# Attention block: the first step's two halves added on VectorE through the PSUM bank of the key sums, ten GpSimd additions a group in place of eleven

## The edit

GpSimd no longer adds the first step of a group. ScalarE copies one half of it into the PSUM bank of the key sums, and VectorE adds the other half into a new buffer `acc_f`. At the end of the group, VectorE adds `acc_f` onto the copied half of GpSimd's sum (`raise_acc`) before it adds the two halves. TensorE's key sums come one batch later, the two inversions move from batches 4 and 5 to batch 5 and the first batch of the next group, and the scaling moves one maximum unit later.

```diff
-COPY_BATCH, HALF_BATCH, SUM_BATCH, INV_BATCH = 2, 3, 3, 4
+FIRST_BATCH = 1
+COPY_BATCH, HALF_BATCH, SUM_BATCH, INV_BATCH = 2, 3, 4, 5
-ADDS = NP - 1
+ADDS = NP - 2
 def adds_through(s):
-    return max(s, 1)
+    return max(s - 1, 1)
...
+            acc_f = sb("acc_f", [128, 2, GQ], F32, two)
...
 # ScalarE, a buffer is free again
-                act.wait_ge(pool_added, ADDS * G + adds_through(old))
+                if old == 0:
+                    act.wait_ge(first_added, G + 1)
+                else:
+                    act.wait_ge(pool_added, ADDS * G + adds_through(old))
...
+            def copy_first(h, gg):
+                G = HG * h + gg
+                act.wait_ge(exp_done, NP * G + 1)
+                wait(act, o_normed, 2 * (G - 1))
+                nc.scalar.activation(ps[:, SUM_BANK, :], pT[:, pair_buffer(gg, 0), 1, :], ACT.Copy).then_inc(first_copied, 1)
...
-            def copy_acc(h, gg):
+            def copy_acc(h, gg, final=False):
                 act.wait_ge(pool_added, ADDS * (G + 1))
-                wait(act, o_normed, 2 * G)
+                if not final:
+                    act.wait_ge(first_added, G + 2)
...
 # GpSimd
-                wait(pool, pool_added, ADDS * G + s - 1)
-                src = acc_p[:] if s > 1 else pT[:, pair_buffer(gg, 0)]
+                wait(pool, pool_added, ADDS * G + s - 2)
+                src = acc_p[:] if s > 2 else pT[:, pair_buffer(gg, 1)]
...
 # VectorE
+            def add_first(h, gg):
+                G = HG * h + gg
+                dve.wait_ge(first_copied, G + 1)
+                nc.vector.tensor_tensor(acc_f[:, gg % 2, :], ps[:, SUM_BANK, :], pT[:, pair_buffer(gg, 0), 0, :], ALU.add
+                                        ).then_inc(first_added, 1)
+            def raise_acc(h, gg):
+                G = HG * h + gg
+                dve.wait_ge(acc_copied, G + 1)
+                dve.wait_ge(first_added, G + 1)
+                nc.vector.tensor_tensor(ps[:, SUM_BANK, :], ps[:, SUM_BANK, :], acc_f[:, gg % 2, :], ALU.add
+                                        ).then_inc(acc_raised, 1)
             def add_halves(h, gg):
-                dve.wait_ge(acc_copied, G + 1)
+                dve.wait_ge(acc_raised, G + 1)
...
                             if (k, i) == (0, 0) and not (first and gg < 2):
+                                invert(h, gg - 2, 1)
+                            if (k, i) == (0, 1) and not (first and gg < 2):
                                 normalise(h, gg - 2)
...
+                            if (k, i) == (FIRST_BATCH, 1):
+                                add_first(h, gg)
                             if (k, i) == (HALF_BATCH, 0) and not (first and gg == 0):
+                                raise_acc(h, gg - 1)
+                            if (k, i) == (HALF_BATCH, 1) and not (first and gg == 0):
                                 add_halves(h, gg - 1)
-                            if k >= INV_BATCH and i == 0 and not (first and gg == 0):
-                                invert(h, gg - 1, k - INV_BATCH)
+                            if (k, i) == (INV_BATCH, 0) and not (first and gg == 0):
+                                invert(h, gg - 1, 0)
```

More of the change, by code:

```diff
@@ L240, in attention_kernel @@
         o_stored = sem("o_stored")
+        first_copied = sem("first_copied")
+        first_added = sem("first_added")
         acc_copied = sem("acc_copied")
+        acc_raised = sem("acc_raised")
         acc_halved = sem("acc_halved")
@@ L817, in head @@
                     for k in range(NK):
+                        if k == FIRST_BATCH:
+                            copy_first(h, gg)
                         exp(h, gg, 2 * k)
@@ L838, in _ @@
             high_o(1)
-            copy_acc(HEADS - 1, HG - 1)
+            act.wait_ge(o_normed, 2 * (NGROUPS - 1))
+            copy_acc(HEADS - 1, HG - 1, final=True)
             for n in range(2, NT3):
@@ L892, in head @@
                         for n in range(2 * k - 2, 2 * k):
-                            if n > 0:
+                            if n > 1:
                                 add_pair(h, gg, n)
@@ L1097, in _ @@
             over_heads(dve, head)
+            invert(HEADS - 1, HG - 2, 1)
             normalise(HEADS - 1, HG - 2)
@@ L1100, in _ @@
             low_o(1)
+            raise_acc(HEADS - 1, HG - 1)
             add_halves(HEADS - 1, HG - 1)
```

## What the kernel has to compute

```
x = x + attention(group_norm(x), w_qkv, w_out, row_tab, col_tab)    # x: (2, 64, 48, 512)

def attention(x, ...):
    q, k, v = split(x_flat @ w_qkv)               # 8 heads of 64, 3072 positions per image
    attn = einsum('bhqd,bhkd->bhqk', q, k) * scale + rel_bias        # row table + column table
    attn = softmax(attn, axis=-1)
    out = einsum('bhqk,bhkd->bhqd', attn, v)
    return out @ w_out
```

## The kernel as it stood

| | |
|---|---|
| median of 3 runs | 3251.94 us (3251.72 to 3252.86) |
| profiled execution | 3253.56 us, span 3251.8 us |
| TensorE busy | 3136.3 us, 96% |
| VectorE busy | 2111.3 us, 65% |
| ScalarE busy | 1748.8 us, 54% |
| GpSimd busy | 2619.3 us, 81% (projection at either end included) |
| granted TensorE clock | 0.991 of full |

### Profiler output for the unedited kernel

How to read it: one execution, slowest core, us unless ns; L and a number is a source line. 1 busy time by engine, 2 the same in 40 slices (tenths; PEclk the granted TensorE clock), 3 DMA queues, 4 the chain that set the end, 5 groups by cost and what they waited for, 6 DMA issues and landing times. The chain is left out here.

```text
span 3251.8 us, 62349 instructions
## 1 busy us (share of the span) xinstructions
PE 3136.3 (96%) x21128; PEld 1966.1 (60%) x21128; DVE 2111.3 (65%) x3643; ACT 1748.8 (54%) x2163; POOL 2619.3 (81%) x1166
## 2 busy tenths in 40 slices
PE   4999969999999999999999999999999999999989
PEld 3888845555555555555555555555555555555567
DVE  6444435777777777776777777767777777766544
ACT  2333315764676467645764676457646764444421
POOL 0222228999999999999999999999999999999930
PEclk9999979999999999999999999999999999999999
DMA  5888881121212121212121212121212121312146
GB/s 222 226 226 226 234 201 28 34 52 45 59 34 52 45 59 34 52 45 61 34 52 45 59 34 52 45 61 33 53 45 59 34 52 45 109 33 63 38 162 230
DMA packets 269597, 266.10 MB, mean 82 GB/s; under 512 B 179920, under 2 KB 190288, under 8 KB 267728
## 3 DMA queue, kind: packets, MB, share of 16 engines
q1 hardware_dynamic: 269264, 261.91, 29.4%
HBM read 153.09 MB, written 108.53 MB: 80 GB/s over the span
## 5 line engine op out<-in xcount | busy, mean ns | idle before, releaser
L882 POOL TENSOR_TENSOR acc_p<-acc_p,pT 128x1024 f32<-128x1024 f32 x864 | 2063.4, 2388 | 83.8 <-ACT pT L784 2.4
L1016 DVE CUSTOM_DVE_ANT_0 junk<-ps,bias 128x1024 bf16<-128x1024 f32 x1152 | 1409.5, 1224 | 740.7 <-PE ps L594 726.7
L784 ACT ACTIVATE pT<-ps 128x1024 f32<-128x1024 f32 x1152 | 1125.4, 1029 | 839.6 <-PE ps L639 820.9
L658 PE MATMUL ps<-pT,v_sb 128*64 128x512 f32 x4608 | 1115.8, 605 | 0.0
L639 PE MATMUL ps<-q_rows,rows 63*128 63x256 f32 x4608 | 917.2, 279 | 0.0
L628 PE MATMUL ps<-q_hi,k_st 64*128 64x512 f32 x2304 | 908.6, 394 | 8.2 <-DMA q_rows<-neg_max 7.6
L630 PE MATMUL ps<-q_hi,k_st 64*128 64x512 f32 x2304 | 911.9, 396 | 0.0
L632 PE MATMUL ps<-q_rows,k_st 64*128 64x512 f32 x2304 | 897.9, 390 | 0.0
L639 PEld LDWEIGHTS ps<-q_rows,rows 63*128 63x128 f32 x4608 | 863.8, 187 | 14.7
L594 PEld LDWEIGHTS ps<-k_max,q_hi 64*128 64x128 f32 x2304 | 299.5, 185 | 479.7 <-DVE maxes L1016 394.0
L594 PE MATMUL ps<-k_max,q_hi 64*128 64x512 f32 x2304 | 538.3, 448 | 40.8 <-DMA k_max<-k_scratch 19.0
(11 more groups left out here) (67 smaller groups left out, 2096.2 us busy)
## 6 DMA issues: line engine op xcount, KB each, us to landing
q_scratch<-qk_stage SPq DMA_DIRECT2D x96, 256.0 KB, 4.0
k_scratch<-qk_stage SPq DMA_DIRECT2D x96, 256.0 KB, 4.2
q_hi<-q_scratch SPq DMA_DIRECT2D x192, 128.0 KB, 2.8
k_st<-k_scratch SPq DMA_DIRECT2D x48, 512.0 KB, 3.9
rows_scratch<-pieces SPq DMA_DIRECT2D x80, 224.0 KB, 4.1
rows<-rows_scratch SPq DMA_DIRECT2D x40, 448.0 KB, 4.9
x_sb<-in_xT SPq DMA_DIRECT2D x8, 1536.0 KB, 10.6
v_scratch<-v_stage SPq DMA_DIRECT2D x48, 256.0 KB, 4.0
```

The lines of the kernel that those rows point to most:

```text
L658: mm = nc.tensor.matmul(ps_o[half * D:(half + 1) * D, :], v_sb[:, j, :], pT[:, pair_buffer(at, s), half, :], start=(s == 0), stop=(s == NP ...
L784: nc.scalar.activation(pT[:, pair_buffer(gg, s)], ps[:, bank:bank + 2, :], ACT.Exp).then_inc(exp_done, 1)
L882: nc.gpsimd.tensor_tensor(dst[:], src, pT[:, pair_buffer(gg, s)], ALU.add).then_inc(pool_added, 1)
L1016: nc.vector.tensor_tensor_reduce(out=junk[:, c, :], in0=banks.rearrange("p a n -> p (a n)"), in1=bias[:, (odd + gl // HG) % 2, cb - c + NC ...
```

## On the chip

Faster: a run takes 0.82% less time than it did.

The changed kernel takes 3225.72 us (median of 4 runs, 3223.36 to 3229.81) against 3251.83 us of the kernel before in the same runs: ratio 0.9918, 95% interval 0.9903 to 0.9933, some 26 us less. The profiled execution has a span of 3223.9 us, against 3251.8 us.

The account below looks back on a forecast made before the run. The prediction took GpSimd's additions (27.1 us a group) and TensorE (about 26.9 us) to share the limit in the middle. From 3252 us it took 10 for the end and about 1 for the steady part: 3241 us, range 3226 to 3257.

Parts of the forecast that it names:

- GpSimd and TensorE share the limit: Middle of the kernel: GpSimd's additions take 27.1 us a group, TensorE alone about 26.9 us, hardly quicker.
- The forecast's 0.1 us a group: Steady part: with ten GpSimd additions TensorE holds the group at about 26.9 us; 96 x 0.1, at most 10 us gained.
- VectorE would pay 5 to 10 us: Steady part: two new additions and the moved scaling start the next unit late, costing 0.05 to 0.1 us a group.
- the steady part: The groups before the end: at most 10 us gained, 5 to 10 us paid by VectorE, about -1 us in sum.
- the end gains about 10 us: Last group: without GpSimd's backlog nearly all waits of ScalarE's exp (6.5 us) and TensorE (up to 5.8 us) go.
- the longest stand: End of the kernel: TensorE stands up to 5.8 us before the last key sums, until the last half-sum arrives.

## Looking back

### Why the direction was right and the gain too small

The forecast was 3241 us, with a range of 3226 to 3257 us; measured were 3225.72 us.

**The main cause is GpSimd's eleventh addition.** With it, GpSimd ran about 10 us behind in the last head (the last addition of a group began 14.4 us behind the end of the exp that it adds, against 3.8 us in the changed kernel) and set the time there and at the end. With one addition less on GpSimd and nothing else changed, the kernel before took 3227.98 us against 3252.29 us. With an idle eleventh addition put back, the changed kernel took 3253.15 us.

**That GpSimd and TensorE share the limit: right, but for one stretch only.** The forecast took the rate of the middle, 11 x 2.46 = 27.1 us a group against TensorE's 26.9, for all 96 groups. In the last head, which is written out and not looped, additions of the same length were 0.14 us apart and not 0.08, 2.52 us each, 27.75 us a group: 8 groups lost 0.8 us each, 6.4 us, which the forecast had not in its sum. With this head run as a further turn of GpSimd's loop, it took 27.10 us a group, and the kernel before got 6.8 us faster. The error was to take one window's spacing for the whole run. The first head has the same wide gaps, but begins without a backlog, and there was slack: ScalarE comes to copy the half-sum only 8.2 us into the next group. TensorE's periods stayed at 26.93 us until the backlog was about 8 us.

The forecast's 0.1 us a group came partly by luck. It divided 1000 us by 444 maximum units and got 27.03 us a group, but the changed kernel, with groups of 26.93 us, has 445 units in the same window. The count is too coarse, and the window holds one of the two long periods that every kernel has. From start to start, the groups before the last head got 6.6 / 84 = 0.08 us shorter.

**That VectorE would pay 5 to 10 us: wrong.** This is the step that failed in the steady part, which was put at about -1 us and was -6.6 us before the last head. The forecast compared the idle time before one unit (0.71 us) with the length of the moved scaling (0.87 us) and took the overlap for lost TensorE time. But between a reduced unit and TensorE's next need of the two banks lies slack. Without the two additions and the copy the changed kernel took 3224.84 us, 0.9 us less than the whole change and inside the scatter, and the changed kernel's groups run at 26.93 us. Its trace shows the slack: the unit behind the scaling still waits 0.22 us for TensorE. The old places of the moved pieces (key sums, half-sum addition, inversion, scaling) were the worse ones. With ten additions in the old order the groups before the last head still lose 5.6 us beyond 26.93 each; in the new order with the additions 0.6 us, and without them 1.5 us. Which of the pieces it was is not shown.

The moves alone, with eleven additions, brought nothing (3251.76 us against 3252.29): the groups before the last head lost 6.8 us as before. In these groups either cause alone is enough to lose most of the 5 to 6 us, so a sum of two separate gains misses them. The moves did help where the backlog was short: in the 23 groups between the two long periods, the first of which gives GpSimd time to catch up, the moves alone lose 0.4 us and the kernel before 1.8 us. Which unit is late in each group under each cause was not followed one by one.

**That the end gains about 10 us: right in kind, near in size.** The last two periods became 9.4 us shorter and the projection 2.9 us, 12.3 together. The forecast read the waits rightly, ScalarE's exp for buffers that GpSimd still had to read and TensorE for the last half-sums, but not that part of the longest stand (5.8 us) was program order: ScalarE's rounding (1.89 us) and VectorE's subtraction (2.29 us) came ahead of the half-sum addition. Nor had it the clock: TensorE's granted clock fell to half during its stands at the end, and it worked 7.8 us at that level before and 3.5 us in the changed kernel; an estimate from these two numbers is about 2 us of the gain.

Without VectorE's price the forecast's own terms, 10 us for the steady part and 10 for the end, give 3232 us. The last head, 6.4 us, is what was missing from them. That all three then add up to the measured time is partly chance, since the first term was 6.6 us and the second 12.3. By profiled spans 6.6 + 6.4 + 12.3 = 25.3 us lie behind the second group's end, and 2.6 us before it, where kernels scatter by 6 us.

**The chain of the end, changed kernel** (start, duration, what):

```profile
3089.43 2.42 POOLq L115
...
3091.94 0.61 ACT ps L829
...
3092.58 0.71 DVE ps L1069
...
3096.39 1.69 DVE ps L1083 x2
...
3099.03 121.65 PE ps L723 x528
```

It still runs through GpSimd's last addition, but now TensorE has stood only 0.9 us for it, because the first projection tile, from 3082 to 3093 us, covers the rest. What stays is a chain of inversion and scaling in which TensorE waits 4.3 us, as before. The new addition in PSUM, 0.71 us, lies on this chain.

### What to carry to other kernels

When an engine off the matmul path runs back to back, follow its backlog through the whole run: the loss shows where the slack before its next reader is used up and at the end, not where the backlog builds up. Read its rate (length plus gap) in each stretch, looped and written-out code apart. A moved piece costs only what it takes beyond the slack to the next use of its buffer, so look for the wait of the engine it should hold up, not for the idle time before one unit. And when two causes delay the same groups, undo both before you call either harmless.

### What the runs showed of the hardware

**Code in a loop and written out.** GpSimd's additions of 2.38 us follow each other after 0.08 us in the loop and 0.14 us in the written-out heads. The same head, moved into the loop, went from the one gap to the other. The Trainium skill, Runtime: NRT & Kernel Launch, section on instruction fetch mechanics, says that a taken branch whose target lies outside the fetched window stops the engine for a fetch, and names this as one reason to unroll. The traces have stands that would fit it: where one two-head turn of the loop ends and the next begins, TensorE stands 2.35 and 2.27 us in the kernel before for nothing that the profile shows; that it is the fetch, no run shows. Between additions the measurement points the other way: GpSimd's looped head is the quicker one, by 0.06 us an instruction, and the kernel got faster by 6.8 us with it. Why the written-out one has the wider gap, no run here shows.

**VectorE beside GpSimd.** Two places in the timelines of the kernel before:

```profile
3091.75 2.29 DVE L1062 TENSOR_TENSOR o_lo<-o_in,o_hi 128x2048 fp32r<-128x2048 f32 x1 [13.97 <-ACT o_hi L796]
3109.53 4.00 DVE L1062 TENSOR_TENSOR o_lo<-o_in,o_hi 128x2048 fp32r<-128x2048 f32 x1 [1.12 <-ACT o_hi L796]
```

```profile
3091.82 4.43 POOL L882 TENSOR_TENSOR acc_p<-acc_p,pT 128x1024 f32<-128x1024 f32 x1
3108.98 2.40 POOL L882 TENSOR_TENSOR acc_p<-acc_p,pT 128x1024 f32<-128x1024 f32 x1
```

Whichever began first kept its length: VectorE's subtraction at 3091.75 us took 2.29 us and GpSimd's addition behind it 4.43 us in place of 2.4; at 3108.98 us the addition began first and the subtraction took 4.00 us. Each waited for about the rest of the other. The same two subtractions in the changed kernel lengthen one addition each, to 4.25 and 4.26 us. The Trainium skill, SBUF — State Buffer, section "SBUF: two separate sides", says that a VectorE instruction with two SBUF inputs and a GpSimd instruction that reads SBUF lock each other out for the whole instruction; by that rule, the trace agrees. The two new VectorE additions of the change have one input in PSUM each, and GpSimd's addition kept its length beside them: 2387 ns on the mean against 2384 ns before.
